# Attention over heads: where the second group's last value products are summed, and where the reciprocals of the row sums lie

### Which function is being tuned?

```python
def proj(W, b):
    y = jnp.einsum('nse,fe->nsf', x, W) + b
    return y.reshape(n, s, h, d).transpose(0, 2, 1, 3)
Q = proj(Wq, bq)
K = proj(Wk, bk)
V = proj(Wv, bv)
scores = jnp.einsum('nqhd,nkhd->nhqk', Q, K) * scale     # n=8, h=1024 (tokens of the 16-head view), 16 x 16
attn = jax.nn.softmax(scores, axis=-1)
out = jnp.einsum('nhql,nlhd->nqhd', attn, V)
...
h = _layernorm(x, axis=-1) * (1 + ca) + sa
x = x + ga * _L0_attn_ref(h, ...)
h = _layernorm(x, axis=-1) * (1 + cb) + sb
x = x + gb * _L0_ffn_ref(h, ...)
```

### What does the change do?

Of each batch's second group, GpSimd's value products are laid out with k innermost (in the first group they stay with k outermost), and VectorE sums them with a reduction (`pool_reduction`), at the start of the next batch's work ahead of `divide`. TensorE sums only the first group's. In the second group, one `divide` multiplication then covers four chunks. The reciprocals of the row sums, in SBUF before, are written to columns of the scores' PSUM banks, but for 16 of the first group that multiply o_acc, which stay in SBUF and take a reciprocal of their own. TensorE waits for `divide` of the group two before ahead of a group's third chunk, since it writes the banks with the reciprocals.

```diff
-        parts_of = lambda c: (0, E, 2 * E) if c % CU == CU - 1 else (E, 2 * E, 0)
+        parts_of = lambda c: (0, E, 2 * E) if c == CU - 1 else (E, 2 * E, 0)
...
-        total, recip = sb("row_sum", [P, CU * H]), sb("row_recip", [P, CU * H])
-        sums = sb("sums", [P, DVE_PV, E])
+        total, recip_last = sb("row_sum", [P, CU * H]), sb("row_recip_last", [P, H])
+        sums = sb("sums", [P, CU, E])
...
+        recip = [ps[:, 2 * g + 1, HH:HH + CU * H] for g in range(2)]
...  value_products (GpSimd)
+                if g == 0:
+                    need(pool, pool_sum_v, t)
...
+                else:
+                    pool.wait_ge(pv_summed, t + 1)
+                    pr = prob_sb[g][:, :].rearrange("p (q k) -> p q k", q=H).unsqueeze(2).to_broadcast([P, H, D, H])
+                    val = qkv[b][:, c, at_v:at_v + E].rearrange("p (d k) -> p d k", d=D).unsqueeze(1).to_broadcast([P, H, D, H])
+                    prod = pv_pool[:, :].rearrange("p (q d k) -> p q d k", q=H, d=D)
+                nc.gpsimd.tensor_tensor(prod, pr, val, ALU.mult).then_inc(pv_prod_ready, 1)
...  values (VectorE)
-                        nc.vector.reciprocal(recip[:, :], total[:, :]).then_inc(recip_v, 1)
+                        if g == 0:
+                            nc.vector.reciprocal(recip_last[:, :], total[:, DVE_PV * H:CU * H])
+                        chunks = DVE_PV if g == 0 else CU
+                        nc.vector.reciprocal(recip[g][:, 0:chunks * H], total[:, 0:chunks * H]).then_inc(recip_v, 1)
...
+            def pool_reduction(t):
+                dve.wait_ge(pv_prod_ready, 2 * t + 2)
+                nc.vector.tensor_reduce(sums[:, CU - 1, :].rearrange("p (q d) -> p q d", q=H),
+                                        pv_pool[:, :].rearrange("p (q d k) -> p q d k", q=H, d=D),
+                                        AX.X, ALU.add).then_inc(pool_sum_v, 1)
...  divide (VectorE)
-                nc.vector.tensor_tensor(o[:, 0:DVE_PV], sums[:, :, :].rearrange("p c (q d) -> p c q d", q=H),
-                                        r[:, 0:DVE_PV], ALU.mult)
-                dve.wait_ge(pv_summed, v + 1)
-                nc.vector.tensor_tensor(o[:, DVE_PV], o_acc.rearrange("p (q d) -> p q d", q=H), r[:, DVE_PV],
-                                        ALU.mult).then_inc(norm_v, 1)
+                last = nc.vector.tensor_tensor(o[:, 0:chunks], sums[:, 0:chunks, :].rearrange("p c (q d) -> p c q d", q=H),
+                                               r[:, 0:chunks], ALU.mult)
+                if g == 0:
+                    dve.wait_ge(pv_summed, t + 1)
+                    last = nc.vector.tensor_tensor(o[:, DVE_PV], o_acc.rearrange("p (q d) -> p q d", q=H),
+                                                   recip_last[:, :].unsqueeze(2).to_broadcast([P, H, D]), ALU.mult)
+                last.then_inc(norm_v, 1)
...  batch (VectorE), between row_max and row_sum of the first group
-                elif b == 1:
-                    divide(t - 1, 0, 1, 16 * i)
                 else:
-                    divide(t - 1, 1, 1, 16 * i - 16)
+                    pool_reduction(t - 1)
+                    divide(t - 1, 1 - b, 1, 16 * i if b == 1 else 16 * i - 16)
...  sum_scores, batch (TensorE)
+                    if j == 2:
+                        need(pe, norm_v, v - 1)
...
-                sum_values(t, 0)
+                sum_values(t)
...
-                sum_values(t, 1)
```

More of the change, by code:

```diff
@@ L93, in attend @@
         qkv = [sb(f"qkv{b}", [P, C, 3 * E]) for b in range(2)]
-        parts_of = lambda c: (0, E, 2 * E) if c % CU == CU - 1 else (E, 2 * E, 0)
-        columns_of = lambda c: slice(E, 4 * E) if c % CU == CU - 1 else slice(0, 3 * E)
+        parts_of = lambda c: (0, E, 2 * E) if c == CU - 1 else (E, 2 * E, 0)
+        columns_of = lambda c: slice(E, 4 * E) if c == CU - 1 else slice(0, 3 * E)
         QK_RING = CU
         qk_prod = [sb(f"qk_prod{r}", [P, D, H, H]) for r in range(QK_RING)]
-        pv_pool = sb("pv_prod_pool", [P, H, H, D])
+        pv_pool = sb("pv_prod_pool", [P, H * E])
         DVE_PV = CU - 1
@@ L119, in attend @@
         pv_prod_ready, pv_summed = sem("pv_prod_ready"), sem("pv_summed")
-        pv_mult_v, pv_sum_v, norm_v = sem("pv_mult_v"), sem("pv_sum_v"), sem("norm_v")
+        pv_mult_v, pv_sum_v, pool_sum_v, norm_v = sem("pv_mult_v"), sem("pv_sum_v"), sem("pool_sum_v"), sem("norm_v")
         stored = [sem(f"out_stored{b}") for b in range(2)]
         score = [ps[:, 2 * g:2 * g + 2, :].rearrange("p a (b s) -> p (a b) s", b=2) for g in range(2)]
+        recip = [ps[:, 2 * g + 1, HH:HH + CU * H] for g in range(2)]
         q_acc = [ps[:, 4 + j, 0:3 * E] for j in range(2)]
@@ L202, in value_products @@
                 pool.wait_ge(qkv_copied, t * C + c + 1)
-                need(pool, pv_summed, v)
-                pr = prob_sb[g][:, :].rearrange("p (q k) -> p k q", q=H)
                 at_v = parts_of(c)[2]
[L206 to L210, removed]
+                if g == 0:
+                    need(pool, pool_sum_v, t)
+                    pr = prob_sb[g][:, :].rearrange("p (q k) -> p k q", q=H).unsqueeze(3).to_broadcast([P, H, H, D])
+                    val = qkv[b][:, c, at_v:at_v + E].rearrange("p (k d) -> p k d", k=H).unsqueeze(2).to_broadcast([P, H, H, D])
+                    prod = pv_pool[:, :].rearrange("p (k q d) -> p k q d", k=H, q=H)
+                else:
[4 more added lines that the diff above has]
+                nc.gpsimd.tensor_tensor(prod, pr, val, ALU.mult).then_inc(pv_prod_ready, 1)
             def batch(t, b, more=True):
@@ L399, in divide @@
                 dve.wait_ge(recip_v, v + 1)
-                r = recip[:, :].rearrange("p (c q) -> p c q", c=CU).unsqueeze(3).to_broadcast([P, CU, H, D])
+                if g == 1:
+                    dve.wait_ge(pool_sum_v, t + 1)
+                r = recip[g].rearrange("p (c q) -> p c q", c=CU).unsqueeze(3).to_broadcast([P, CU, H, D])
                 o = out[b][:, :, g * CU:g * CU + CU, :].rearrange("p q c d -> p c q d")
-                nc.vector.tensor_tensor(o[:, 0:DVE_PV], sums[:, :, :].rearrange("p c (q d) -> p c q d", q=H),
-                                        r[:, 0:DVE_PV], ALU.mult)
-                dve.wait_ge(pv_summed, v + 1)
-                nc.vector.tensor_tensor(o[:, DVE_PV], o_acc.rearrange("p (q d) -> p q d", q=H), r[:, DVE_PV],
-                                        ALU.mult).then_inc(norm_v, 1)
+                last = nc.vector.tensor_tensor(o[:, 0:chunks], sums[:, 0:chunks, :].rearrange("p c (q d) -> p c q d", q=H),
[5 more added lines that the diff above has]
+                last.then_inc(norm_v, 1)
             def batch(t, b, more=True, far=True, i=None):
@@ L474, in _ @@
                 batch(NB - 2 + b, b, more=b == 0, far=False)
+            pool_reduction(NB - 1)
             divide(NB - 1, 1, 1, NB // 2 * 16 - 16)
@@ L515, in sum_scores, with sum_values @@
                     last.then_inc(qk_summed, 1)
[L517 to L520, removed]
+            def sum_values(t):
+                pe.wait_ge(pv_prod_ready, 2 * t + 1)
+                need(pe, norm_v, 2 * t - 1)
                 for k in range(H):
-                    last = nc.tensor.matmul(o_acc, ident[:, :], flat(pv_pool[:, k, :, :]),
+                    last = nc.tensor.matmul(o_acc, ident[:, :], pv_pool[:, k * E:k * E + E],
                                             start=k == 0, stop=k == H - 1)
```

### What did one profiled run look like?

The page is one execution under the profiler, slowest core; times in us unless marked ns, Lnnn a source line. Parts: engine busy times, 40 slices in busy tenths (PEclk is TensorE's granted clock), DMA queues, the critical chain, the costliest instruction groups (busy, mean ns, idle before and its releaser), DMA issues. The chain is left out here.

```text
span 1034.2 us, 14474 instructions
## 1 busy us (share of the span) xinstructions
PE 811.9 (79%) x4705; PEld 700.8 (68%) x4705; DVE 649.3 (63%) x1179; ACT 303.7 (29%) x501; POOL 663.2 (64%) x403
## 2 busy tenths in 40 slices
PE   4895999999999982678689949206999999999700
PEld 3784788888888872678457737205999999999600
DVE  4449898999999895799672213103555555555338
ACT  3312243132432110311143414003445544455200
POOL 3967497987979863465347777770555555555653
PEclk9898899999999995766589979656999999999955
DMA  5990100101010002342121111112555555555176
GB/s 170 213 202 5 41 21 22 41 1 41 12 29 21 1 20 90 123 177 83 67 83 62 52 49 52 52 52 76 171 169 162 162 168 164 171 167 154 57 262 230
DMA packets 79504, 100.63 MB, mean 97 GB/s; under 512 B 25872, under 2 KB 52144, under 8 KB 79344
## 3 DMA queue, kind: packets, MB, share of 16 engines
q1 hardware_dynamic: 70384, 81.46, 28.0%
q0 software_dynamic: 9088, 18.76, 5.4%
HBM read 58.46 MB, written 37.53 MB: 93 GB/s over the span
## 5 line engine op out<-in xcount | busy, mean ns | idle before, releaser
L193 POOL TENSOR_TENSOR attend_qk_prod<-attend_qkv 128x2048 f32<-128x2048 f32 x64 | 235.2, 3702 | 68.9 <-ACT attend_qkv L263 68.9
L1084 POOL DMA_INDIRECT results_scratch<-expert_y,expert_row x156 | 149.8, 960 | 137.6 <-DVE expert_y L1202 99.5
L513 PE MATMUL ps<-attend_qk_prod,ident 128*128 128x256 f32 x1024 | 230.4, 383 | 0.0
L513 PEld LDWEIGHTS ps<-attend_qk_prod,ident 128*128 128x128 f32 x1024 | 196.0, 193 | 29.5
L842 POOL DMA_INDIRECT slots_scratch<-h_rows,slot x128 | 126.6, 989 | 64.5 <-issue 38.4
L1155 ACT ACTIVATE expert_hid<-ps,w_b 128x512 f32<-128x512 f32 x156 | 106.5, 688 | 138.5 <-PE ps L1109 138.3
L1117 PE MATMUL ps<-w_b,expert_hid 128*128 128x128 f32 x1248 | 145.6, 275 | 0.0
L1117 PEld LDWEIGHTS ps<-w_b,expert_hid 128*128 128x128 f32 x1248 | 142.4, 192 | 0.1
L382 DVE TENSOR_REDUCE attend_sums<-attend_pv_prod_dve 128x128 f32<-128x2048 f32 x48 | 107.8, 2272 | 0.0
L375 DVE TENSOR_TENSOR attend_pv_prod_dve<-ps,attend_qkv 128x2048 f32<-128x2048 f32 x48 | 107.2, 2260 | 0.0
L1176 DVE CAST expert_x_high<-ps 128x512 fp32r<-128x512 f32 x39 | 27.0, 692 | 115.0 <-PE ps L1098 115.0
(11 more groups left out here) (155 smaller groups left out, 1196.9 us busy)
## 6 DMA issues: line engine op xcount, KB each, us to landing
slots_scratch<-attend_zeros SPq DMA_DIRECT2D x4, 2535.0 KB, 32.3
expert_x<-slots_scratch SPq DMA_DIRECT2D x39, 260.0 KB, 3.0
w_b<-in_w_pack SPq DMA_DIRECT2D x39, 258.0 KB, 2.5
w<-in_w SPq DMA_DIRECT2D x39, 256.0 KB, 2.7
combine_y<-results_scratch SPq DMA_DIRECT2D x16, 512.0 KB, 7.1
attend_x<-in_x SPq DMA_DIRECT2D x8, 512.0 KB, 4.3
o_scratch<-attend_out SPq DMA_DIRECT2D x8, 512.0 KB, 3.3
merge_o<-o_scratch SPq DMA_DIRECT2D x8, 512.0 KB, 3.5
```

The source lines that it names most:

```text
L193: nc.gpsimd.tensor_tensor(qk_prod[c % QK_RING][:, :, :, :], q.unsqueeze(3).to_broadcast([P, D, H, H]), kk.unsqueeze(2).to_broadcast([P, D, ...
L513: last = nc.tensor.matmul(score[g][:, j, :], ident[:, :], flat(qk_prod[c % QK_RING][:, d, :, :]), start=d == 0, stop=d == D - 1)
L1084: nc.gpsimd.indirect_dma_start(scr["results"], bass.IndirectOffsetOnAxis(ap=row[b][:, q:q + 1], axis=0), y[b][:, q, :], None).then_inc(y_s ...
```

### How fast was the old version?

| | |
|---|---|
| time, median of 3 runs | 1033.11 us (1032.99 to 1034.91) |
| the profiled execution's own time | 1036.07 us |
| its span | 1034.2 us |
| busy share of the span: TensorE, VectorE, GpSimd, ScalarE | 79%, 63%, 64%, 29% |
| 16 `divide` multiplications of three chunks (L402): shortest, median, longest | 548, 558, 3929 ns |
| 48 value reductions of VectorE (L382) | 107.8 us, 2272 ns each |
| 16 value products of GpSimd (L207) | 65.2 us, 4076 ns each |
| 64 score products of GpSimd (L193) | 235.2 us, 3702 ns each |
| 512 matmuls of `sum_values` (L522) | 62.5 us busy |
| last `divide` multiplication of attention starts at | 402.2 us |

### What happened to the run time?

The edit cost 0.71% of the run time.

The changed kernel took 1041.23 us (median of 7 executions, 1038.97 to 1045.83) against 1034.56 us (1032.99 to 1036.29): a ratio of 1.0071, 95% interval 1.0047 to 1.0096. It became slower by 0.7%.

The account below looks back on a forecast made before the run. VectorE and TensorE together bound the 43.4 us batch; 2.6 us less over about six batches is 15.6 us, the tail adds about 2, start and remaining waits leave 13 saved: 1020 us, 1014 to 1029 in 8 of 10.

Parts of the forecast that it names:

- The step that failed: At a batch's end TensorE loses 3.73 us, so its next work comes earlier and most of VectorE's 2.4 us waits closes.
- The `divide` that could not run beside a GpSimd product: Second group's `divide`, 3.07 us with both inputs in SBUF, should take about 0.7 us with reciprocals in PSUM.
- VectorE's sum, about 0.2 us less a batch: VectorE per batch: reduction adds 2.27 us, extra reciprocal 0.2; `divide` saves 2.4, the o_acc multiplication 0.28; nearly even.
- The end of attention, 2 us more: In the tail, VectorE's last reduction has nothing to hide behind and adds about 2 us.
- The strongest way to a slower time: `divide` stays long despite PSUM reciprocals, VectorE gains 2.2 us work a batch, about 1037 us; slower by over 0.2%: 0.07.

### Why was the prediction wrong?

It forecast 1020 us (1014 to 1029), 13 us saved; the kernel took 1041.23 us, 6.7 us more than before. Point by point:

- **The main cause.** In a steady batch TensorE lost 3.73 us of matmuls, and the time went into a wait, not into the next work. The next batch's input, normalised and transposed (hT), goes through one PSUM tile in two halves: four transposes of TensorE, which ScalarE empties into hT, then four more. ScalarE empties the first four only behind the exponentials, which hang on VectorE's row maximum. So the first four transposes came earlier and the second four did not: TensorE idled 3.99 us ahead of them where it had idled 0.95, and the scores behind them began 5.36 instead of 5.51 us after the row maximum. That is why next to nothing was gained. The loss came from TensorE's clock: at the end of the idle stretch the granted clock was 0.50 (1.2 GHz) where it had been 1.00, and the next two chunks of scores took 8.12 instead of 7.07 us. That half of a batch went from 21.17 to 22.07 us and a batch from 43.4 to 44.35; over five batches these halves took 110.24 instead of 106.04 us, 4.2 us more. With 16 idle matmuls put back in the place of the removed ones, and all else as changed, the scores took 7.07 us again, the five halves 105.83 us, and the kernel 1039.05 us, where on the same chip the changed kernel took 1044.6 and the kernel before 1037.21.
- **The step that failed** was "its next transposes, scores, projections and ScalarE's copies come that much earlier, so most of the 2.4 us of VectorE's waits closes"; the sum behind it took the whole 2.4 us. The scores came 0.15 us earlier, counted from the row maximum, and then ran slower. VectorE's wait for them grew from about 0.8 to 1.76 us. Its wait for the deviation (the standard deviation that a later batch is normalised by) stayed at 1.66 us: it stands behind projections that follow the value sum of the first group, 3.73 us, which the change kept.
- **What the step would have needed.** With the first half of hT written ahead of the exponentials it came true in part: the wait for the scores vanished, the other fell to 0.82 us, and the good batches took 41.66 us, of which VectorE was busy for 40.57; 40.8 had been forecast for the change as it stood. That kernel still took 1038.01 us (1031.41 to 1044.55) beside 1037.21 before. Two batches of its profile took 45.2 and 45.3 us. In them TensorE idled 6.5 and 3.5 us ahead of its projections, for ScalarE's copies that also stand behind exponentials, and the clock fell to 0.50. And a small VectorE multiplication of two SBUF inputs started 0.9 and 0.6 us behind the start of a GpSimd product and waited for that product's end. With that multiplication's input in PSUM as well the kernel took 1025.13 us beside 1034.88 before.
- **The `divide` that could not run beside a GpSimd product**: right. With one input in PSUM it took 0.69 us for four chunks instead of 3.07 for three. With the reciprocals in PSUM alone, on the kernel before, it took 0.55 us for three chunks in the middle of a GpSimd product (280.31 us, the product from 279.28 to 282.92). The Trainium skill, page SBUF — State Buffer, section Who interferes with whom, says that a VectorE instruction with two SBUF inputs contends with a GpSimd instruction that reads SBUF; the trace agrees, as the long `divide` ended at 281.96 us, 0.18 us behind the end of GpSimd's third product (270.62 + 3 x 3.72 = 281.78).
- **VectorE's sum, about 0.2 us less a batch**: right. It was busy 40.87 us in a batch before (276.51 to 319.91) and 40.65 us after (230.84 to 275.18). But it bought nothing: with the reciprocals in PSUM alone, on the kernel before, the batch stayed at 43.40 us and the wait for the scores grew to 2.39 us. In the half of a batch where both savings fell, VectorE and TensorE did not bound the time as engines full of work; a chain through VectorE, ScalarE and TensorE did, and neither saving lay on it. In the other half VectorE works without a gap but for its wait for the deviation, and there the change took nothing away: 22.23 us before, 22.27 after.
- **The end of attention, 2 us more**: right, 21.57 instead of 19.35 us, as the last reduction has nothing to hide behind. Ahead of it the last batch's first half won 0.7 us.
- **The strongest way to a slower time** was a `divide` that stays long in spite of its reciprocals in PSUM, at about 1037 us. The slower time came another way: a fall of TensorE's clock had not been in the forecast at all.
- **TensorE's new wait for `divide` ahead of a group's third chunk**, which the forecast had left out, cost nothing that shows: in batch 0 it held TensorE for 3.51 us (until 82.23, just behind the `divide` that ended at 82.13), and for 9.38 us in a second profile. Yet the next batch's second row maximum came 40.2 us after the landing of x in both, and 41.5 us before the change.
- **What stays open.** From the landing of the third batch's x to the end of attention the change cost 4.7 us in the profiles (325.38 against 320.72), and 0.4 us more behind it; the timed difference is 6.7 to 7.4 us. What makes up the 1.6 to 2.3 us that are left was not settled. The landing itself moved by up to 5.1 us between two profiles of the changed kernel (79.70 and 84.83 us). It seems to go with the chip: on one chip it came at 83.02 to 85.32 us in four profiles, one of them of the kernel before with only its reciprocals moved to PSUM; on another at 81.36 us for the kernel before and 80.50 us for the changed kernel with both further edits. The kernel before took 1037.21 us on the first chip and 1034.88 on the other. No profile of the unaltered kernel before was taken on the first, so a part of the change in it is not excluded.

The order of costs is therefore: 4.2 us from the slow clock behind the idle stretch and 2.2 us from the end of attention, against 0.7 us won in the last batch and 1.6 us in batch 1, counted from 0 (its first half went from 23.53 to 21.91 us; in a second profile of each kernel it took 22.47 and 22.23, so most of the 1.6 us is not sure).

### What carries over to other kernels?

Before work is taken off an engine, ask what its next instruction waits for: if that hangs on another engine that is not earlier, the saving turns into idle time, and on TensorE the idle time can cost clock on top. Two engines busy for 94% and 98% of a period, as VectorE and TensorE were here, are not proof that their sums set the period; follow the chain from one repeated instruction to its next occurrence, through every engine, and look for the link to reorder. Here one reordered instruction of ScalarE and one small operand moved to PSUM turned the same change from 0.7% slower into 0.9% faster; what these two edits would give without the change was not run.

### What did the runs show of the hardware?

- An idle stretch of about 4 us on TensorE ended with the granted clock at 0.50, and 32 matmuls of 256 columns behind it (the scores of two chunks) took 8.0 to 8.2 instead of 7.07 us. So it did in another place: behind 3.50 us of idle time the clock stood at 0.50, and two matmuls of 384 columns took 1.65 us. Idle stretches of 0.95 to 1.57 us left the clock at 1.00, and the same two matmuls took 0.91 us behind one of 1.57. The Trainium skill, page TensorE: Matmul & The Clock Gate, section Why this matters for your kernels, warns of idle gaps between bursts of matmuls; the trace agrees, with 0.50 behind the long gaps.
- A VectorE multiplication of 128x8 elements, both inputs in SBUF, took 2.82 and 3.03 us when it fell within a GpSimd product, and ended within 0.03 us of the product's end (134.98 and 134.95; 180.24 and 180.22). With one input in PSUM it took 0.16 us. When it started just ahead of the boundary between two products it took 0.30 us, and ended at the boundary with both inputs in SBUF (262.71 to 263.01, the boundary at 262.96, in the kernel before; 305.83 to 306.13, the boundary at 306.09, in the kernel with the first half of hT written early); with no product running it took 0.17 us (87.65 us in the kernel before). So 0.9 us more or less in its start decided over 2.7 us. The executions of that kernel spread over 13 us, and over 3.4 us with one input in PSUM (ten executions and four); that this instruction makes the whole spread is likely, not shown.
- GpSimd's value product of 2048 elements took 4.05 to 4.12 us with k outermost and 4.49 to 4.55 us in the changed layout. It was off the critical path.
